# Attention and gated feed-forward block: the value product as three rounded products in the query bank

## What was changed

The value product of step n-2 is made by `three` from rounded halves: `wv_hi`, `wv_lo` (128x128) and `ctx_hi`, `ctx_lo` (128x512). It moves from slot 2 and bank 7 to the end of slot 6 and bank 6. ScalarE writes the high halves (the context in slot 4, the weights in slot 7), VectorE the low halves (the weights in slot 3, the context in slot 5, ahead of that slot's additions). The addition to the sum moves from slot 3 to slot 7. The second queries of a step wait for it; the context product no longer does. Steps 2 and 3 are taken out of the loop.

```diff
@@ tensor
+            def values_split(n):
+                pe.wait_ge(wv_split, n + 1)
+                pe.wait_ge(ctx_split, n + 1)
+                three(bank(6), (m["wv_hi"][:, :], m["wv_lo"][:, :]),
+                      (m["ctx_hi"][:, :], m["ctx_lo"][:, :])).then_inc(o_psum, 1)
...
             def attend(n, u, j):
                 if j == 0:
                     pe.wait_ge(probt_done, 8 * n + 8)
                     pe.wait_ge(c_loaded[u], 8 * (n - u) + 16)
-                    if isinstance(n, int) and n == NP - 1:
-                        pe.wait_ge(ctx_done, n)
-                    else:
-                        after(pe, o_added, n)
+                    after(pe, ctx_done, n)
...
                     if tau == 0:
+                        if not (isinstance(n, int) and n < 3):
+                            pe.wait_ge(o_added, n - 2)
                         queries(n, 1, u)
-                    if tau == 2 and not (isinstance(n, int) and n < 2):
-                        values(n - 2, u, bank(7))
...
+                    if tau == (7 if last else 6) and not (isinstance(n, int) and n < 2):
+                        if last:
+                            pe.wait_ge(y_done, TB)
+                        else:
+                            pe.wait_ge(q_split, 2 * n + 3)
+                        values_split(n - 2)
...
-            step(1, 1)
-            with pe.Fori(1, NP // 2 - 1) as i:
+            for n in range(1, 4):
+                step(n, n % 2)
+            with pe.Fori(2, NP // 2 - 1) as i:
...
-            pe.wait_ge(y_done, TB)
+            pe.wait_ge(o_added, NP - 2)
             values(NP - 2, 0, bank(6))
@@ scalar
+            def value_weights_hi(n, u):
+                act.wait_ge(wv_loaded[u], 8 * (n - u) + 16)
+                after(act, o_psum, n)
+                split_hi(m["wv_hi"][:, :], m["wv_now"][:, u, :]).then_inc(wv_hi_done, 1)
+
+            def context_hi(n, u):
+                act.wait_ge(ctx_done, n + 1)
+                split_hi(m["ctx_hi"][:, :], m["ctx"][:, u, :]).then_inc(ctx_hi_done, 1)
...
+                    if tau == 4 and not (isinstance(n, int) and n < 2):
+                        context_hi(n - 2, u)
+                    if tau == 7 and not first and not last:
+                        value_weights_hi(n - 1, 1 - u)
@@ vector
+            def value_weights_lo(n, u):
+                dve.wait_ge(wv_hi_done, n + 1)
+                split_lo(m["wv_lo"][:, :], m["wv_now"][:, u, :], m["wv_hi"][:, :]).then_inc(wv_split, 1)
+
+            def context_lo(n, u):
+                dve.wait_ge(ctx_hi_done, n + 1)
+                split_lo(m["ctx_lo"][:, :], m["ctx"][:, u, :], m["ctx_hi"][:, :]).then_inc(ctx_split, 1)
...
                     if tau == 3:
                         if not early:
-                            add_output(n - 2, bank(7))
+                            value_weights_lo(n - 2, u)
                         chunk_reciprocal(c)
...
+                    if tau == 5 and not early:
+                        context_lo(n - 2, u)
+                    if tau == 7 and not early:
+                        add_output(n - 2, bank(6))
                     for i in ADDS_AT.get(tau, ()):
                         add_level(c, u, i)
```

More of the change, by code:

```diff
@@ L141, in layout @@
     put(weights_at, [
+        ("ctx_hi", [P, S], F32R), ("ctx_lo", [P, S], F32R), ("wv_hi", [P, VD], F32R), ("wv_lo", [P, VD], F32R),
+    ])
+    put(weights_at, [
         ("w1_hi", [P, HT, FP], F32R), ("w1_lo", [P, HT, FP], F32R),
@@ L214, in block_kernel @@
         probt_psum, probt_done = sem("probt_psum"), sem("probt_done")
+        wv_hi_done, wv_split, ctx_hi_done, ctx_split = (sem(n) for n in ("wv_hi_done", "wv_split", "ctx_hi_done", "ctx_split"))
         ctx_psum, ctx_done, o_psum, o_added = sem("ctx_psum"), sem("ctx_done"), sem("o_psum"), sem("o_added")
```

## What the kernel has to compute

```python
x = x + _layernorm(attention(_layernorm(x)))
x = x + _layernorm(ffn(_layernorm(x)))        # silu(x W1) * (x W2), then W3, weights through NF4

# attention, 32 heads, low rank 192 (queries) and 64 (keys and values), value head 128
kvu = (kv_nope @ Wkv_up.T + bkv_up)...        # k_nope and v for each head
attn = softmax(q @ k.T / sqrt(192))
o = attn @ v                                   # per head
out = sum over heads of (o @ Wo.T) + bo
```

## Baseline

| what | value |
|---|---|
| median of 3 runs | 1533.1 us (1531.46 to 1533.36) |
| the profiled execution | 1533.12 us, span 1531.3 us, granted clock 0.992 |
| PE busy in the span | 1495.2 us (98%) |
| DVE, ACT, POOL busy in the span | 1186.9, 859.0, 450.1 us |
| one step, 800 to 816 us | PE 16.00, DVE 14.56, ACT 10.99, POOL 7.04 us busy; clock 1.00 |
| chain that ended last | PE 93% of the span, DVE 3% |

### One profiled run, no edit

How to read it: one execution, slowest core, us unless ns; L and a number is a source line. 1 busy time by engine, 2 the same in 40 slices (tenths; PEclk the granted TensorE clock), 3 DMA queues, 4 the chain that set the end, 5 groups by cost and what they waited for, 6 DMA issues and landing times.

```text
span 1531.3 us, 29373 instructions
## 1 busy us (share of the span) xinstructions
PE 1495.2 (98%) x7572; PEld 1089.7 (71%) x7572; DVE 1186.9 (78%) x3014; ACT 859.0 (56%) x1951; POOL 450.1 (29%) x580
## 2 busy tenths in 40 slices
PE   7989999999999999999999999999889999999997
PEld 6866676766767667676676776767558888878886
DVE  7778999989989899899998999989867643444413
ACT  4566676776767767667676676766632432222211
POOL 0033443444434444344443444434300000000000
PEclk9999999999999999999999999999989999999999
DMA  8733223232232322323323222232332210010000
GB/s 295 259 93 97 67 71 92 65 92 71 71 93 65 86 78 70 94 65 78 86 66 97 66 79 84 65 93 71 97 102 77 77 56 1 0 55 0 28 1 27
DMA packets 109937, 119.78 MB, mean 78 GB/s; under 512 B 36944, under 2 KB 79824, under 8 KB 109904
## 3 DMA queue, kind: packets, MB, share of 16 engines
q1 hardware_dynamic: 109616, 118.58, 27.5%
q10 hardware_dynamic: 288, 0.79, 0.2%
HBM read 97.30 MB, written 21.95 MB: 78 GB/s over the span
## 4 chain that ended last, share of the span: by engine, by line
PE 93%; DVE 3%; DMA 1%; SPq 1%; ACT 1%; issue 0%; DVEq 0%
PE banks L408 17%; PE banks L410 16%; PE banks L409 16%; PE banks L511 14%; PE banks L497 14%; PE banks L520 3%; PE banks L489 2%; PE banks L486 2%; PE banks L488 2%; PE banks L490 2%; PE banks L487 2%; PE banks L542 1%; PE banks L532 1%; DMA x_all<-x_dram 1%; PE banks L429 1%; DMA wr_in<-wq_ropeT_dram 0%
## 5 line engine op out<-in xcount | busy, mean ns | idle before, releaser
L794 ACT ACTIVATE prob_t<-banks 128x512 f32<-128x512 f32 x512 | 305.7, 598 | 243.4 <-PE banks L497 243.3
L1227 DVE TENSOR_REDUCE negmax<-banks 128x1 f32<-128x512 f32 x512 | 348.9, 687 | 71.1 <-PE banks L410 65.6
L813 ACT ACTIVATE prob<-banks,negmax 128x512 f32<-128x512 f32 x512 | 352.8, 689 | 81.9 <-DVE negmax L1227 36.6
L912 POOL TENSOR_TENSOR w_neg<-below,w_neg 128x256 f32<-128x256 f32 x384 | 316.1, 823 | 129.2 <-DVE w_pos L1018 97.0
L497 PE MATMUL banks<-ident,prob 128*128 128x128 f32 x2048 | 306.2, 272 | 2.7 <-ACT prob_t L794 2.7
L497 PEld LDWEIGHTS banks<-ident,prob 128*128 128x128 f32 x2048 | 254.8, 140 | 70.1 <-ACT prob L813 3.0
L408 PE MATMUL banks<-kv_lo,qe_hi 128*128 (+1 forms) x512 | 256.2, 500 | 1.1 <-DVE qe_lo L967 1.1
L511 PE MATMUL banks<-prob_t,c_now 128*64 128x512 f32 x1024 | 233.8, 599 | 0.0
L410 PE MATMUL banks<-kv_hi,qe_hi 128*128 (+1 forms) x512 | 201.0, 393 | 0.0
L409 PE MATMUL banks<-kv_hi,qe_lo 128*128 (+1 forms) x512 | 200.7, 392 | 0.0
L912 POOL TENSOR_TENSOR w_neg<-below,minus 128x256 f32<-128x256 f32 x64 | 47.4, 741 | 506.3 <-DVE above L1008 506.3
(11 more groups left out here) (134 smaller groups left out, 2189.5 us busy)
## 6 DMA issues: line engine op xcount, KB each, us to landing
m_now<-m_rows SPq DMA_DIRECT2D x64, 512.0 KB, 3.4
inv_sum<-inv_row SPq DMA_DIRECT2D x128, 128.0 KB, 3.1
m_rows<-m_st SPq DMA_DIRECT2D x16, 512.0 KB, 4.0
w_in<-w_ffn_dram SPq DMA_DIRECT2D x64, 128.0 KB, 2.9
c_now<-c_rows SPq DMA_DIRECT2D x64, 128.0 KB, 4.0
dq<-w_out SPq DMA_DIRECT2D x64, 128.0 KB, 2.6
dq_in<-dq SPq DMA_DIRECT2D x22, 256.0 KB, 2.8
wn_in<-wq_nope_dram SPq DMA_DIRECT2D x16, 256.0 KB, 4.2
```

The source lines that it names most:

```text
L794: act.activation(m["prob_t"][:, u, s, :, t * P:(t + 1) * P], bank(4 + tau % 2).rearrange("p (j q) -> p j q", j=TB), ACT.Copy).then_inc(pro ...
L813: act.activation(m["prob"][:, tau, :], bank(tau % 4), ACT.Exp, bias=m["negmax"][:, tau:tau + 1], accum_out=m["rowsum"][:, u, tau:tau + 1]) ...
L912: pool.tensor_tensor(m["w_neg"][:, :], m["below"][:, i, :], m["minus1"][:, :] if i == 0 else m["w_neg"][:, :], ALU.add).then_inc(pool_step, 1)
L1227: dve.tensor_reduce(m["negmax"][:, tau:tau + 1], bank(tau % 4), AX_X, ALU.max, negate=True).then_inc(max_done, 1)
```

## Forecast, written ahead of the run

TensorE was taken to bound the attention, busy for all 16.00 us of a step. 0.82 + 0.10 + 0.70 - 0.85 made about 0.75 us a step, about 46 us over 61 steps: 1578 us, range 1566 to 1592.

## On the chip

Run time went up by 3.9%.

| | before | after |
|---|---|---|
| median | 1532.3 us (1531.46 to 1533.36, 4 runs) | 1592.9 us (1589.78 to 1594.34, 4 runs) |
| profiled execution, span | 1533.12, 1531.3 us | 1592.61, 1590.8 us |
| granted clock | 0.992 | 0.992 |
| PE busy | 1495.2 us (98%) | 1508.8 us (95%) |
| DVE busy | 1186.9 us | 1239.3 us |

The change makes the kernel slower: ratio 1.0392, 95% interval 1.0374 to 1.0410, or 60.6 us between the medians. 1592.9 us lies 0.9 us outside the range of the prediction.

A forecast was written before the change was run, and what follows sets the result against it.

The forecast's parts named there:

- The gap before the value product: End of slot 6: TensorE waits each step for VectorE's low half of the context, 0.82 us.
- the restart: Behind that wait: the release and first weight load, no longer hidden, add perhaps 0.1 us a step.
- The value product itself: On TensorE: the old product leaving slot 2 removes 0.85 us a step; three rounded products add about 0.70.
- VectorE's load: VectorE's work grows from 14.56 to about 15.3 us a step, below the new 16.75, so not the bound.
- The second queries: Slot 7's later addition ends about when they want bank 6; may add another 0.1 us a step.
- its own four terms: Net per attention step: 0.82 wait, 0.10 restart, 0.70 new products, less 0.85 removed, given as about 0.75 us.
- The other side: Split context ready before slot 6 ends, no wait: 0.15 us over 62 steps give 1524 us; chance of faster 0.05.

## Review

### Why the time rose, and why the prediction was close but short

The forecast was 1578 us in a range of 1566 to 1592; 1592.9 was measured, 60.6 us above the kernel before where about 46 had been forecast. The direction, the main wait and the saving of the product were right. Two costs at the sides were left out of the sum: the wait of the second queries and the end of the attention.

**The main cause.** The kernel is 60.6 us slower because TensorE waits in each of the 61 middle steps for the low half of the context, 0.95 us each time, or 58 us. VectorE makes that half behind the maximum of slot 5, which itself comes 5.74 us behind that of slot 4, with the chunk's comparison in between; TensorE gets to the end of slot 6 earlier. With the high half made in slot 1 and the low half in slot 3, the same work and the same product, the kernel took 1546.2 us instead of 1592.9, and the gap before the value product was back to the 0.35 us that it had before. With the low half one slot later the wait grew by 1.39 us. Beside those 58 us, the product itself saves 0.17 us a step (10 us), and the second queries (0.10 us a step, 6 us) and the end of the attention (5.95 us) add to the time.

**The gap before the value product (predicted 0.82 us and 0.10 for the restart, together 0.92).** Right, and near in size: 0.95. The subtraction ends 7.02 us behind the start of slot 4's maximum, and TensorE goes on 0.15 us later. It could be told ahead because both ends hang on the same event, the scores of slot 4. TensorE's way from there to the end of slot 6 and VectorE's way to the end of the subtraction don't depend on how early or late the step starts, so the difference comes back in every step.

**The value product itself (0.85 us removed, 0.70 added).** Right. The three products take 0.77 us up to the next product, but that next one then starts 0.09 us sooner than behind transposes, so 0.68 is added. With the low half made in slot 3, and the addition ahead of slot 7's maximum so that the second queries don't wait for it either, the step was 15.86 us against 16.00: a gain of 0.14, where 0.15 was forecast. The Trainium skill, page "TensorE: Matmul & The Clock Gate", section "Wait — 56ns, not 53.3ns?", gives 215.7 ns from start to start for 512 columns at the full clock. The trace has 0.22 to 0.24 us for rounded float32, a little more, and the trace decides.

**VectorE's load (forecast to rise to about 15.3 us a step and not to be the bound).** Right for the kernel after, with the size a little low: 15.50 us busy in a step of 16.91. But the work is not free. With the splits alone added to the kernel before, and no product reading them, the time rose from 1534.1 to 1543.8 us, because VectorE finished the normalised context only 0.15 us before TensorE started on it, where it had been 0.57. In the kernel after, TensorE starts the value product only four slots later, and that cost doesn't appear.

**The second queries (named, "may add another 0.1 us a step", and left out of the sum).** This is one step that failed. The second queries of a step wait for the addition to the sum, and the wait was real: 0.06 and 0.14 us in turn. With the addition put ahead of the maximum of slot 7 the kernel took 1586.7 us instead of 1592.9, and the step fell from 16.91 to 16.80. The forecast had placed the end of the addition and the start of the queries at about the same time, and then counted the better case. With this 0.10 and the 0.95 of the gap, the sum is 0.95 + 0.68 - 0.85 + 0.10 = 0.88; the trace has 0.91, so 0.03 are left over. The forecast had 0.75 (its own four terms make 0.77). That is 54.7 us in 60 steps instead of 46 in 61.

**The end of the attention (not in the sum at all).** This is the other step that failed: 5.95 us. In the last step the value product stands in slot 7 and waits 0.94 us for VectorE's work on the projected rows, and with it the last transposes come 1.2 us later than before. SyncE's queue holds the first feed-forward weights behind a load that waits for that value product. They were asked for 14.9 us behind the last step's context product, where it had been 1.3 us ahead of it, and TensorE went on with them another 2.3 us later. The work behind that wait ran at a granted clock of 0.50, where it had been 1.00, and took 1.3 us longer. The step ahead of the last took 1.4 us more, and 0.2 came back behind the last context product. What each of these would save by itself was not run. With the product moved in full float32 and without any split the end cost 6.2 us, so it belongs to the place and not to the rounding.

**The other side (1524 us with the wait gone).** It did not come. With the waits for the low half and of the second queries both gone the kernel took 1532.6 us, ratio 0.9987 to the kernel before. The steps gained 8.4 us, the end of the attention took 4.4 of them back, and in the profiled run the start took another 4.2, with a granted clock of 0.50 in two stretches of the first 104 us. Whether the start would do so in each run is not shown.

### What to carry to other kernels

When a product is given to an in-order engine at a new place, write down for each of its inputs the last operation that makes it, and time both from the event that they share: a difference that hangs on one event comes back in each step, and an earlier start does not take it up. Two ends that were forecast to fall together cost 0.1 us a step here; give such a tie a price in the sum. Go through the first and the last steps by themselves too. And look at what else waits for the moved signal, above all a DMA queue in order, where a load that nobody hurries for stands ahead of one that somebody does.

### What the runs showed of the hardware

A wait of 0.7 us in each step of 16.9 us left the granted clock at 1.00 throughout the steps, while one of 2.1 us in each was followed in 38 of 60 steps by a stretch of about 3 us at 0.50, where a rounded product took 0.43 us instead of 0.23. That made a step 1.5 us longer on top of the wait: the last 1.4 us of waiting cost up to 2.9. It was seen in one profiled run. In the kernel after a single wait of 2.1 us at the end of the attention was followed by such a stretch too.

VectorE's load alone does not tell whether it holds TensorE up. At 95% busy, with nothing using its new results, the kernel still lost 0.3 us in every other step, where a product follows closely on VectorE's normalised context. At 97% busy, with the two waits taken away by another order, TensorE was idle for none of 300 us.
